# Value products of the vision attention in groups of four steps, with six probability buffers

## The edit

The value products are issued at every fourth step, four steps' worth at once, the latest of them two steps behind the score just made; before, two steps' worth at every second step. There are six buffers of probabilities and not four. The extra tick of step 15 comes ahead of the block of value products. Since units have 26 steps, the block that ends unit 1 also holds the first two products of unit 2; ScalarE's copy of unit 1's output stands one pair of steps later for it. The closing stage gets the first four buffers, as before.

```diff
-VPROBS = 4
+VPROBS = 6
...
-        tail = Tail(..., spare[:], prob[:], vals[:]..., total[:], g[:])
+        tail = Tail(..., spare[:], prob[:, 0:4], vals[:]..., total[:], g[:])
...
                         if u + 1 < VUNITS and j == VSTEPS - 1:
                             flip(u + 1)
-                        if j % 2:
-                            first = u * VSTEPS + j - 3
-                            if first >= 0:
-                                value(*divmod(first, VSTEPS))
-                            if u + 1 < VUNITS and j == MID_TICK:
-                                tick(u + 1, next(ticks))
-                            if first >= 0:
-                                value(*divmod(first + 1, VSTEPS))
+                        if u + 1 < VUNITS and j == MID_TICK:
+                            tick(u + 1, next(ticks))
+                        if (u * VSTEPS + j) % 4 == 3:
+                            for k in range(max(u * VSTEPS + j - 5, 0), u * VSTEPS + j - 1):
+                                value(*divmod(k, VSTEPS))
                         if u + 1 < VUNITS and j in LAST_TICK:
                             tick(u + 1, next(ticks))
...
-                        if u and j == 1:
+                        if u and j == (3 if u == 2 else 1):
                             out_copy(u - 1)
```

More of the change, by code:

```diff
@@ L2458, in folded_attention @@
         warm = sb("warm", [P, 1])
-        tail = Tail(m, ctx, fT, avg, wsc, tern, bf1, bf2, spare[:], prob[:], vals[:].rearrange("p t k -> p (t k)"), total[:], g[:])
+        tail = Tail(m, ctx, fT, avg, wsc, tern, bf1, bf2, spare[:], prob[:, 0:4], vals[:].rearrange("p t k -> p (t k)"), total[:], g[:])
         (group_ps, moved, ones_ready, tick_ps, max_done, hl_ready, flip_ps, mt_ready, scores, probs, values, summed0, summed1,
```

## The program it belongs to

```python
s = g @ keys.T / sqrt(128)               # g: 512 tokens x 64, keys: 6404 x 64
p = exp(s - max(s, axis=-1))             # max from an earlier bf16-split product
out = (p @ values) / p.sum(axis=-1)      # values: 6404 x 64
update = satt * fold(out) + batt         # goes into the tokens, and into g of the next layer
```

## Where the time went without the edit

| | |
|---|---|
| median of three runs | 1741.3 us |
| the profiled execution, its own time | 1745.39 us |
| its span, granted clock | 1743.6 us, 0.974 |
| TensorE matmul busy | 1646.7 us (94%) |
| VectorE busy | 1479.1 us (85%) |
| ScalarE busy | 1220.6 us (70%) |
| GpSimd busy | 284.2 us (16%) |

### Profiler output for the unedited kernel

One profiled execution on the slowest core, in us unless ns is written; L12 is line 12 of the kernel. 1 busy time (PEld: TensorE's weight loads), 2 busy tenths in 40 slices (PEclk: granted clock), 3 DMA queues, 4 the chain that ended last, 5 costly groups with the idle time before them and its releaser, 6 DMA issues. The chain is left out here.

```text
span 1743.6 us, 33575 instructions
## 1 busy us (share of the span) xinstructions
PE 1646.7 (94%) x13283; PEld 530.6 (30%) x13283; DVE 1479.1 (85%) x1785; ACT 1220.6 (70%) x2138; POOL 284.2 (16%) x254
## 2 busy tenths in 40 slices
PE   7899999999999999999999998999979999998798
PEld 3332222222222222222222224334523333332343
DVE  5899999999999999999999966696577787875645
ACT  3529999999999999999999995673254333343422
POOL 2510000000000000000000020802525444455000
PEclk9989999999999999999999998999989999999799
DMA  4213020020020200200130002120100000000010
GB/s 104 26 18 49 6 26 7 2 30 2 9 23 2 27 5 2 30 2 9 23 86 1 2 1 86 36 71 16 49 1 1 1 1 1 1 22 0 7 36 25
DMA packets 23717, 36.79 MB, mean 21 GB/s; under 512 B 6508, under 2 KB 18382, under 8 KB 22783
## 3 DMA queue, kind: packets, MB, share of 16 engines
q1 hardware_dynamic: 23560, 34.65, 10.5%
HBM read 22.55 MB, written 0.52 MB: 13 GB/s over the span
## 5 line engine op out<-in xcount | busy, mean ns | idle before, releaser
L1289 DVE TENSOR_REDUCE at_mx_sb<-ps 128x2 f32<-128x992 f32 (+1 forms) x832 | 919.1, 1180 | 11.1 <-PE ps L1072 11.1
L1274 ACT ACTIVATE ca_prob_sb<-ps 128x512 f32<-128x512 f32 x1632 | 883.5, 599 | 32.6 <-PE ps L1114 20.9
L1129 PE MATMUL ps<-ca_prob_sb,ca_vs_sb 128*32 128x256 f32 (+1 forms) x6320 | 526.8, 399 | 11.0 <-ACT ca_ao_sb L1219 7.3
L1072 PE MATMUL ps<-ca_ks_sb,ca_qs_sb 48*128 48x496 bf16 (+1 forms) x1664 | 312.8, 373 | 3.6 <-DVE at_mx_sb L1289 2.5
L1114 PE MATMUL ps<-ca_qs_sb,ca_ks_sb 50*128 50x512 bf16 x1632 | 315.6, 388 | 0.0
L1129 PEld LDWEIGHTS ps<-ca_prob_sb,ca_vs_sb 128*32 128x32 f32 x6320 | 127.2, 108 | 338.4 <-ACT ca_prob_sb L1274 177.4
L2690 ACT ACTIVATE vl_prob_sb<-ps 128x1024 f32<-128x1024 f32 x104 | 104.9, 1008 | 176.2 <-PE ps L2575 170.3
L1114 PEld LDWEIGHTS ps<-ca_qs_sb,ca_ks_sb 50*128 50x128 bf16 x1632 | 76.7, 93 | 327.5 <-ACT ca_prob_sb L1274 314.1
L2807 POOL TENSOR_TENSOR vl_total_sb<-vl_total_sb,vl_prob_sb 128x512 f32<-128x512 f32 x96 | 135.3, 1410 | 131.1 <-ACT vl_prob_sb L2690 128.0
L1361 POOL CAST at_hl_sb<-at_top_sb 128x8 bf16<-128x8 f32 x16 | 3.1, 191 | 887.3 <-DVE at_top_sb L1296 887.3
L2702 DVE TENSOR_REDUCE vl_mx_sb<-ps 128x2 f32<-128x1024 f32 (+1 forms) x112 | 125.7, 1141 | 24.4 <-PE ps L2553 23.7
(11 more groups left out here) (512 smaller groups left out, 1417.0 us busy)
## 6 DMA issues: line engine op xcount, KB each, us to landing
ca_ks_sb<-im_work_sb SPq DMA_DIRECT2D x14, 306.0 KB
mi_weights_sb<-m_w SPq DMA_DIRECT2D x16, 256.0 KB, 3.0
ca_ks_sb<-im_work_sb SPq DMA_DIRECT2D x14, 204.0 KB
im_work_sb<-ctx_T SPq DMA_DIRECT2D x1, 2401.5 KB, 13.1
mi_even_sb<-c_even SPq DMA_DIRECT2D x1, 2048.0 KB, 8.8
mi_anchors_sb<-c_odd SPq DMA_DIRECT2D x1, 2048.0 KB, 8.0
mi_anchors_sb<-c_odd_back SPq DMA_DIRECT2D x1, 2048.0 KB, 7.6
ca_ao_sb<-ctx_rows SPq DMA_DIRECT2D x3, 576.0 KB, 12.1
```

Source lines behind the costliest of these rows:

```text
L1072: ins = nc.tensor.matmul(A[s % 2][:, h, 0:width], x.qs[64 * h:64 * h + SPLIT_ROWS, g, hf * HALF + qt * P:hf * HALF + (qt + 1) * P], x.ks[g ...
L1129: ins = nc.tensor.matmul(PV[32 * k:32 * k + 32, cols], vs[:, v:v + 32], x.prob[:, (n0 + 2 * (t % 2) + h) % PROBS, cols], start=t < 2 and p ...
L1274: nc.scalar.activation(x.prob[:, n % PROBS, :], score_bank(u, e), ACT.Exp, scale=scale).then_inc(probs, 1)
L1289: nc.vector.tensor_reduce(mx[:, u % 2].rearrange("p (h t) c -> p h t c", h=2)[:, :, qt, c:c + 1], A[s % 2][:, :, 0:width], AX.X, ALU.max). ...
```

## A guess before measuring

TensorE was taken to set the pace, now also waiting for VectorE on the ring of PSUM pairs: +12 for those waits, 3.6 saved by other vanished blocks, +2 at unit 2, sum +10, giving 1750 us, range 1738 to 1758.

## Timing with the edit

New time over old: 1.0111, so slower.

The changed kernel takes 1761.97 us (median of six runs, 1756.33 to 1762.66), the kernel before 1740.95 us beside it (1737.01 to 1745.52). The ratio is 1.0111, 95% interval 1.0094 to 1.0127: 19 us slower, between 16 and 22 (the two medians are 21.0 us apart). One of the 29 executions of the kernel before that were taken beside the experiments was slow, 1871.69 us at a granted clock of 0.844, and enters no ratio.

The account below looks back on a forecast made before the run.

Parts of the forecast that it names:

- main mechanism: Ring of three PSUM pairs, steps with ticks: the second score after two back-to-back ticks waits about 1.3 us for VectorE.
- TensorE sets the pace at 6.07 us for two steps with ticks: Steps taking maxima for the next unit: two scores, three ticks and a value block on TensorE take 6.07 us.
- Each vanished block saves 0.26 us: TensorE going into and out of a value block: 0.26 us each, 6.8 us off for 26 of 52 blocks.
- A wait of 1.3 us, a net loss of 1.0 us per four steps, 12 times: Steps with ticks: TensorE stands 1.3 us for VectorE, less 0.26 saved, net 1.0 about 12 times: +12 us.
- The 14 other vanished blocks save 3.6: Vanished value blocks other than the 12 or so counted with the ring wait: they save 3.6 us.
- +2 us at unit 2, where a block spans two units: Unit 2 starts inside a block: first value product waits for ScalarE's copy of the sum, maxima come sooner after: +2 us.
- The six buffers only keep the exponentials from waiting for values and give nothing back themselves: Six probability buffers: they only keep exponentials from waiting for values; no gain of their own.
- The way to a faster kernel: VectorE's adds slip into long blocks, late pair empty in time, saved switches stand alone: 1735 us; faster by over 0.2%: 0.16.

## Afterwards

### Why the prediction was right in its main mechanism and wrong in its sum

The forecast was slower, 1750 us with a range up to 1758, from a sum of +10 us. The kernel became slower by 19 us (1761.97 us, ratio 1.0111). The side and the main mechanism were right; the size was not. The step that failed is the term for the vanished value blocks that lay outside the ticks: forecast to save 3.6 us, they cost 2.9. Of the 19 us, 16 are accounted for below and 3 are not.

**The main cause, shown.** TensorE waits for VectorE on the shared ring: this is worth 14.6 us. 13 of the 25 value blocks that vanished lay in steps with ticks, the products for the next unit's maxima. There TensorE makes two ticks back to back, and ticks and scores share a ring of three PSUM pairs. The tick that follows reuses the pair of the first of the two and waits 0.23 us until VectorE has reduced it, and the second score after them reuses the pair of the second and waits 1.09 us; the long value block that follows leaves VectorE idle for 2.06 us. Four such steps take 13.20 us and not 12.13. With the value products in pairs again among the ticks alone they took 12.13 us and the kernel was 1.0019 times the one before; with four-step blocks kept and only one tick of each four steps moved to the front of the block they took 12.12 us, ratio 1.0021. The 14.6 us are the difference between the changed kernel, from its first exponential to its last, and the one with pairs among the ticks.

**TensorE sets the pace at 6.07 us for two steps with ticks.** Right: with VectorE's reductions cut to half in the kernel before, four steps still took 12.13 us.

**Each vanished block saves 0.26 us.** Right where nothing waits: four steps without ticks went from 8.25 to 7.99 us. With VectorE's reductions cut to half and GpSimd's sums cut to 64 columns, four steps with ticks took 11.88 us, against 12.13 in the kernel before: the same saving. The two kinds of product lie differently on the array, 64 rows by 128 columns for scores and ticks, 128 by 64 for values, as the shapes in the trace say. The Trainium skill's page TensorEngine Tiling (Array Packing), section Key Properties, states that a change of the tiling mode drains the engine; by that rule the trace agrees, 0.26 us for a way in and out. No run changed the tiling alone, so that this change is what costs the 0.26 us is not shown.

**A wait of 1.3 us, a net loss of 1.0 us per four steps, 12 times.** Right in its size, 1.32 and 1.07 us, and a little short in all: 13 blocks and 14.6 us, where the forecast had 12 us.

**"The 14 other vanished blocks save 3.6."** This is the step that failed: the blocks were priced at what leaving them out saves, and nothing was asked about what TensorE would wait for without them. There were 12 others. Only six of them save 0.26 us each, 1.6 us together. The remaining six lie around the changes of unit. There the old blocks were what TensorE did while it had to wait anyway, for the turned maxima (1.14 us of waiting after) and for the reciprocal of 3.36 us (1.29 us). With the blocks gone the waits are bare, and each of the changes to units 1 and 3 costs 1.07 + 1.18 = 2.25 us instead of saving 0.5. With these the term is −1.6 + 4.5 = +2.9 us and not −3.6. With a copy in the reciprocal's place, the second of these waits went (9.15 us for four steps and not 10.48). The wait for the maxima is read from the trace alone; no run took it away.

**+2 us at unit 2, where a block spans two units.** Right, though the forecast gave no working for the 2: the stretches there rose by 0.85 + 1.32 = 2.2 us, with the forecast waits in the trace, 0.78 us for the copy of the sum and 2.54 us for the new `g`. But the same question should have been put to the other two changes. All three come to 6.7 us.

**"The six buffers only keep the exponentials from waiting for values and give nothing back themselves."** Most likely wrong. The kernel before had two waits of an exponential, 4.4 us in all, for a buffer that VectorE had not yet added during the update. They are gone, and in the kernel with pairs among the ticks the two places are 1.44 and 1.42 us shorter. Six buffers with nothing else changed were not run, so the cause of this share is argued from the waits' absence and not shown. It was luck that it worked against the missed term: without these 2.9 us the forecast would have been further off.

The sum as measured between the exponentials is 14.6 + 6.7 − 1.6 − 2.9 (buffers), and −0.8 for the extra tick of step 15 that now stands ahead of the block: 16.0 us. This last part is 0.25 us in each of three units, as much as one way into and out of a block: before, that tick stood inside the block and split it. The sum puts the kernel at 1757, inside the forecast's range. The ratio says 19 us, with 16 as the interval's lower end; what the other 3 us are, no trace located. They may be no part of the mechanism. The two profiled executions are 17.1 us apart, of which 1.0 came ahead of the first exponential. And that first exponential, which all the work before the attention precedes, began at 1321.6 us in the kernel before, at 1322.6 in the changed one, but at 1317.6 with one tick moved and at 1313.2 with pairs among the ticks, where this work is the same: single executions scatter there by more than is missing.

**The way to a faster kernel**, VectorE's adds slipping into the long blocks so that the late pair is empty in time, did not come about: its order is fixed, the adds stand between the reductions, and it stood idle for 2.06 us from one block to the first tick behind it.

### What to carry to other kernels

Work that is merged into longer blocks is also taken out of the places where it lay, so for each place ask what TensorE would have waited for there without it; a block that looks like cost at the end of a unit may be free. Where two engines share a ring of three buffers, count the ring through one whole period with both engines' fixed orders, and look first at two uses in a row that the same slow engine has to empty: moving one of them gave back 1.1 us of every 13.2. VectorE's mean busy share of 84% says little by itself: in the steps that lost the time, it and TensorE stood in turn. Where a stretch is longer than its instructions explain, read the granted clock of that stretch before looking for a cause in the edit.

### What the runs showed of the hardware

An add of VectorE on two SBUF operands did not run beside GpSimd's add in any trace here. Alone it takes 0.67 to 0.69 us; begun while GpSimd's add of 1.27 us ran, it took for instance 1.13, 1.20, 1.43 or 1.67 us. In the traces of both kernels such an add ended 0.54 to 0.61 us after GpSimd's, whenever it had begun. It holds the other way round too: in the kernel before, where VectorE's add began 0.04 to 0.17 us ahead of GpSimd's, it took its 0.68 or 0.69 us and GpSimd's took 1.64 to 1.78 us. With GpSimd's adds cut to 0.32 us, VectorE's adds had a median of 0.69 us. Reductions of PSUM were not held up so: 1.14 us from start to start of the next, with GpSimd's add under them. The Trainium skill's page SBUF — State Buffer, section SBUF: two separate sides, calls the port pair of the two engines an exclusive lock, held for a whole instruction, which a VectorE operation with two SBUF inputs needs against a GpSimd operation that reads SBUF; by that rule the traces agree. For this kernel it means that a faster VectorE gains less than it saves: reductions shorter by 0.5 us each won 0.54 us of four steps, where 1.32 us of waiting lay.

The same wait of TensorE, 2.5 us for the new `g`, was followed by a granted clock of 0.50 for some 3 us in two profiled executions (with half reductions, and with a copy in the reciprocal's place) and left it at 1.00 in that of the changed kernel. Where the clock fell, the four steps took 14.2 to 14.3 us and not 12.64.
